# Reordering the head of an attention and expert kernel: biases, scores, x-logits, norms and weight subtractions

## The edit

TensorE runs the first transform before it waits for the biases; the scores of each group are moved ahead of the x-logits, and one of two filler sequences is dropped. VectorE reads the x-logits in PSUM, without ScalarE's copy to SBUF. The steps that split the bias are shared between ScalarE and GpSimd. The norms of the last group go from GpSimd to ScalarE, and of the eight low parts of `w13` GpSimd now makes five and VectorE three, at other places. The first load of x is in two halves. Some VectorE and ScalarE steps change places. Declarations of buffers and semaphores are cut here.

```diff
 END = STEP - (LT - USED)
-SPLITS, DVE_LOW = 8, 2
+SPLITS, EARLY_LOW, POOL_LOW = 8, 2, 5
 W = D + 2
...
-            tokens_in(0)
+            sp.dma_start(x[:, 0:TS, :], x_dram[0][:, 0:TS, :]).then_inc(s_x_half, 16)
+            sp.dma_start(x[:, TS:TG, :], x_dram[0][:, TS:TG, :]).then_inc(s_x[0], 16)
             sp.dma_start(front[:], front_in).then_inc(s_front, 16)
...
-            def scaled_bias():
-
-                pick = bias[:, BIAS["pick"]]
-                pool.wait_ge(s_bias, 16)
-                nc.gpsimd.tensor_scalar(bqkv[:], bias[:, BIAS["bqkv"]], float(S), None, ALU.mult).then_inc(s_bq, 1)
-                pool.wait_ge(s_bq, 1)
-                nc.gpsimd.tensor_copy(b_high[:], bqkv[:]).then_inc(s_bq, 1)
+            def bias_parts():
+
                 pool.wait_ge(s_bq, 2)
-                nc.gpsimd.tensor_tensor(b_rest[:], bqkv[:], b_high[:], ALU.subtract).then_inc(s_bq, 1)
-                pool.wait_ge(s_bq, 3)
-                nc.gpsimd.tensor_copy(b_mid[:], b_rest[:]).then_inc(s_bq, 1)
+                nc.gpsimd.tensor_tensor(b_rest[:], bqkv[:], b_high[:], ALU.subtract).then_inc(s_brest, 1)
+                pool.wait_ge(s_brest, 1)
+                nc.gpsimd.tensor_copy(b_mid[:], b_rest[:]).then_inc(s_bmid, 1)
+                pool.wait_ge(s_bmid, 1)
+                nc.gpsimd.tensor_tensor(b_rest[:], b_rest[:], b_mid[:], ALU.subtract).then_inc(s_brest, 1)
                 pool.wait_ge(s_bq, 4)
-                nc.gpsimd.tensor_tensor(b_rest[:], b_rest[:], b_mid[:], ALU.subtract).then_inc(s_bq, 1)
-                nc.gpsimd.tensor_scalar(b_parts[:], b_high[:], pick[:, 0:1], None, ALU.mult).then_inc(s_bq, 1)
-                nc.gpsimd.tensor_scalar(b_mid[:], b_mid[:], pick[:, 1:2], None, ALU.mult).then_inc(s_bq, 1)
-                pool.wait_ge(s_bq, 7)
-                nc.gpsimd.tensor_tensor(b_parts[:], b_parts[:], b_mid[:], ALU.add).then_inc(s_bq, 1)
-                nc.gpsimd.tensor_scalar(b_low[:], b_rest[:], pick[:, 2:3], None, ALU.mult).then_inc(s_bq, 1)
-                pool.wait_ge(s_bq, 9)
-                nc.gpsimd.tensor_tensor(b_parts[:], b_parts[:], b_low[:], ALU.add).then_inc(s_bq, 1)
-
-            scaled_bias()
+                nc.gpsimd.tensor_tensor(b_parts[:], b_pick[:, 0, :], b_pick[:, 1, :], ALU.add).then_inc(s_bsum, 1)
+                pool.wait_ge(s_bsum, 1)
+                pool.wait_ge(s_bq, 5)
+                nc.gpsimd.tensor_tensor(b_parts[:], b_parts[:], b_pick[:, 2, :], ALU.add).then_inc(s_bsum, 1)
+
+            bias_parts()
             nc.gpsimd.memset(fill[:], 0.0).then_inc(s_fillz, 1)
-            pool.wait_ge(s_fillz, 1)
-            pool.wait_ge(s_back, 16)
-            nc.gpsimd.tensor_copy(fill[:, :, D], pad_row).then_inc(s_fill, 1)
-            nc.gpsimd.tensor_copy(xn2[:, EARLY_TILES:NT, D], token_row).then_inc(s_tokens, 1)
-
             def high_of_w13(c):
...
             norm1(1, TS, TG)
-            for c in range(SPLITS):
+            pool.wait_ge(s_fillz, 1)
+            pool.wait_ge(s_back, 16)
+            nc.gpsimd.tensor_copy(fill[:, :, D], pad_row).then_inc(s_fill, 1)
+            nc.gpsimd.tensor_copy(xn2[:, EARLY_TILES:NT, D], token_row).then_inc(s_tokens, 1)
+            for c in range(EARLY_LOW + 1):
                 high_of_w13(c)
-            for c in range(DVE_LOW, DVE_LOW + 3):
+            pool.wait_ge(s_of, 1)
+            for c in range(EARLY_LOW):
                 low_of_w13(c)
+            for c in range(EARLY_LOW + 1, SPLITS):
+                high_of_w13(c)
             norm1(2, 0, TG)
-            pool.wait_ge(s_x1, 1)
-            for c in range(DVE_LOW + 3, SPLITS):
+            pool.wait_ge(s_of, 2)
+            for c in range(EARLY_LOW, POOL_LOW):
                 low_of_w13(c)
-            norm1(3, 0, TG)
...
+            def bias_picks():
+
+                pick = bias[:, BIAS["pick"]]
+                act.wait_ge(s_bias, 16)
+                nc.scalar.activation(bqkv[:], bias[:, BIAS["bqkv"]], ACT.Copy, scale=float(S)).then_inc(s_bq, 1)
+                nc.scalar.activation(b_high[:], bias[:, BIAS["bqkv"]], ACT.Copy, scale=float(S)).then_inc(s_bq, 1)
+                act.wait_ge(s_bq, 2)
+                nc.scalar.activation(b_pick[:, 0, :], b_high[:], ACT.Copy, scale=pick[:, 0:1]).then_inc(s_bq, 1)
+                act.wait_ge(s_bmid, 1)
+                nc.scalar.activation(b_pick[:, 1, :], b_mid[:], ACT.Copy, scale=pick[:, 1:2]).then_inc(s_bq, 1)
+                act.wait_ge(s_brest, 2)
+                nc.scalar.activation(b_pick[:, 2, :], b_rest[:], ACT.Copy, scale=pick[:, 2:3]).then_inc(s_bq, 1)
+
             def deviations1(part, n):
...
-                act.wait_ge(s_nm1, f + 1)
+                act.wait_ge(s_nm1, min(f + 1, 3))
                 for t in range(first, end):
...
-            def x_logits_out(g):
-                act.wait_ge(s_xlp, g + 1)
-                nc.scalar.activation(xl_[:, g * TG:(g + 1) * TG, :].rearrange("p t e -> p (t e)"),
-                                     x_lg[:, g * TG * E:(g + 1) * TG * E], ACT.Copy).then_inc(s_xlc, 1)
-
             def router_products_out():
...
+            bias_picks()
             deviations1(group(0), 1)
...
             spectrum(0)
-            router_out()
             deviations1(group(1), 2)
...
             exponents(0)
+            router_out()
             spectrum(1)
...
                 load_table(ACT.Sqrt)
+                if f == 1:
+                    norm1(NG - 1, 0, TS)
                 of_out(f)
                 z_out(f)
+                if f == 1:
+                    norm1(NG - 1, TS, TG)
                 if f + 1 < NG:
+                    deviations3(g)
                     spectrum(f + 1)
-                    deviations3(g)
                     norm3(g, 0, 2)
...
                     load_table(ACT.Exp)
-                    x_logits_out(f + 1)
                     norm3(g, TS, TG)
...
+                if g == 0:
+                    hold(s_x_half, 16)
+                    for t in range(TS):
+                        V.bn_stats(st1[:, t, :], x[:, t, :]).then_inc(s_st1, 1)
                 hold(s_x[g], 16)
-                for t in range(g * TG, (g + 1) * TG):
+                for t in range(g * TG + (TS if g == 0 else 0), (g + 1) * TG):
                     V.bn_stats(st1[:, t, :], x[:, t, :]).then_inc(s_st1, 1)
...
-            def centred_weights():
+            def weight_means():
...
                 V.tensor_scalar(bmean[:], bsum[:], -1.0 / D, None, ALU.mult).then_inc(s_centre, 1)
+
+            def centred_weights():
+
                 dve.wait_ge(s_centre, 5)
...
                 dve.wait_ge(s_lgm, g + 1)
-                dve.wait_ge(s_xlc, g + 1)
-                V.tensor_tensor(logits[:], logits[:], xl_[:, g * TG:(g + 1) * TG, :], ALU.add).then_inc(s_lg, 1)
+                dve.wait_ge(s_xlp, g + 1)
+                V.tensor_tensor(logits[:], logits[:], x_lg[:, g * TG * E:(g + 1) * TG * E].rearrange("p (t e) -> p t e", e=E),
+                                ALU.add).then_inc(s_lg, 1)
...
             scales1(1, 2, 2)
-            centred_weights()
-            V.tensor_copy(tri[:], tri_f).then_inc(s_const, 1)
             filtered(0)
...
             negated(0)
+            weight_means()
             total(0)
...
             weighted(0)
-            low_of_w13(0)
+            centred_weights()
             spread(0)
+            V.tensor_copy(tri[:], tri_f).then_inc(s_const, 1)
             stats1(2)
...
             filtered(1)
-            low_of_w13(1)
             moments1(2, NG, 3)
...
                 if not ended:
+                    low_of_w13(POOL_LOW)
                     inverted3(g)
...
                     gaps(g)
+                    for c in range(POOL_LOW + 1, SPLITS):
+                        low_of_w13(c)
                 for r in ended:
...
                 pe.wait_ge(s_xt2[g * TG // RING], 16)
-                at_least(pe, s_xlc, g)
+                at_least(pe, s_lg, g)
                 for t in range(TG):
...
                 if f >= 2:
-                    pe.wait_ge(s_xlc, f)
-                    pe.wait_ge(s_xnp, TG * (f - 2) + TS * (q + 2))
+                    pe.wait_ge(s_lg, f - 1)
+                if f == 3:
+                    pe.wait_ge(s_xn, TG + TS * (q + 1))
+                elif f == 2:
+                    pe.wait_ge(s_xnp, TS * (q + 2))
                 elif f == 1:
...
-            pe.wait_ge(s_bq, 10)
-            pe.wait_ge(s_dc, 2)
-            biases(0)
             pe.wait_ge(s_front, 16)
...
             transform(0, 1)
-            centred_router()
+            pe.wait_ge(s_dc, 2)
+            pe.wait_ge(s_bsum, 2)
+            biases(0)
             projection(0, 0)
             projection(0, 1)
-            transform(1, 0)
             pe.wait_ge(s_const, 3)
             scores(0)
+            transform(1, 0)
+            centred_router()
+            transform(1, 1)
             router_products()
-            transform(1, 1)
             biases(1)
...
             x_logits(0)
```

(34 more changed lines are left out.)

## The computation

```python
def layernorm(x): ...            # (x - mean) / sqrt(var + 1e-5)

x: (8, 512, 128) float32
# attention in the frequency domain, 16 heads of 8
qkv = layernorm(x) @ w_qkv.T + b_qkv
xf  = fft over the 512 positions, the first 64 frequencies kept, times freq_q, freq_k, freq_v
scores = sum over the head's 8 values of real(q_f * conj(k_f))     # the other 448 are 0
out = real(inverse-type transform of softmax(scores over 512) * v_f)
x = x + layernorm(out @ w_out.T + b_out)
# mixture of 8 experts, the best 2 of each token
h = layernorm(x);  logits = h @ router_w
weights = softmax(top2(logits))
y = sum over the 2 experts of weight * ((silu(h @ w1[e]) * (h @ w3[e])) @ w2[e])
x = x + layernorm(y)
```

## Baseline

| quantity | before |
|---|---|
| time, median of 3 runs | 268.1 us (267.69 to 270.45) |
| profiled execution, its own time | 268.14 us |
| span of its profile | 266.3 us |
| granted TensorE clock, mean | 0.859 of full speed |
| busy: TensorE, VectorE, ScalarE, GpSimd | 78%, 62%, 64%, 63% |
| granted clock 0 to 10, 30 to 40, 50 to 60, 80 to 90 us | 1.00, 0.66, 0.56, 0.77 |
| first expert product starts | 86.7 us |

### Profiler output for the unedited kernel

One profiled execution on the slowest core, in us unless ns is written; L12 is line 12 of the kernel. 1 busy time (PEld: TensorE's weight loads), 2 busy tenths in 40 slices (PEclk: granted clock), 3 DMA queues, 4 the chain that ended last, 5 costly groups with the idle time before them and its releaser, 6 DMA issues.

```text
span 266.3 us, 5484 instructions
## 1 busy us (share of the span) xinstructions
PE 206.6 (78%) x1394; PEld 178.0 (67%) x1395; DVE 164.6 (62%) x651; ACT 169.3 (64%) x568; POOL 166.9 (63%) x189
## 2 busy tenths in 40 slices
PE   8489989989983988999999999999999996000000
PEld 8477967968872766888888889898898985000000
DVE  3858569996668795444444456777677442511784
ACT  2255632944946856777777777777777778911673
POOL 8999149677777317777777770277777777770000
PEclk9979867858779599999999999999999999655555
DMA  7999990011321204454544475333433311115922
GB/s 236 418 314 396 393 431 16 25 59 49 101 78 60 69 1 131 129 133 145 171 145 140 138 73 151 89 90 99 122 92 90 98 51 49 50 59 150 329 83 79
DMA packets 42823, 36.84 MB, mean 138 GB/s; under 512 B 8388, under 2 KB 39108, under 8 KB 42295
## 3 DMA queue, kind: packets, MB, share of 16 engines
q1 hardware_dynamic: 38480, 27.76, 33.7%
q0 software_dynamic: 4320, 8.89, 10.5%
q10 hardware_dynamic: 6, 0.01, 0.0%
HBM read 18.81 MB, written 17.83 MB: 138 GB/s over the span
## 4 chain that ended last, share of the span: by engine, by line
PE 64%; DVE 12%; POOL 8%; ACT 7%; issue 4%; DMA 3%; SPq 1%; POOLq 0%; ACTq 0%
PE pair L1557 15%; PE pair L1485 8%; PE pair L1486 8%; PE pair L1487 8%; PE pair L1549 7%; POOL yo L633 4%; PE pair L1464 3%; PE pair L1399 3%; PE pair L1454 3%; PE pair L1367 2%; DMA yb<-yo 2%; DVE x L982 2%; PE pair L1355 1%; ACT squares L659 1%; ACT xn L675 1%
## 5 line engine op out<-in xcount | busy, mean ns | idle before, releaser
L592 POOL DMA_INDIRECT xg<-xn,slots x64 | 61.8, 966 | 30.2 <-issue 18.3
L1557 PEld LDWEIGHTS pair<-w,hidt 128*128 128x128 f32 x348 | 50.5, 190 | 11.7 <-issue 5.7
L1557 PE MATMUL pair<-w,hidt 128*128 x348 | 54.6, 279 | 0.0
L1043 DVE TENSOR_TENSOR hid<-pair,gate 128x256 f32<-128x256 f32 x87 | 36.8, 423 | 18.9 <-ACT gate L714 18.1
L1485 PE MATMUL pair<-w13h,xh 128*128 x87 | 42.6, 490 | 5.8 <-DVE xl L1038 5.7
L714 ACT ACTIVATE gate<-pair 128x256 f32<-128x256 f32 x87 | 33.3, 383 | 21.4 <-PE pair L1487 21.2
L1038 DVE TENSOR_TENSOR xl<-pair,xh 128x128 fp32r<-128x128 f32 x87 | 25.3, 291 | 32.3 <-ACT xh L710 32.1
L633 POOL DMA_INDIRECT yo<-fill,out_rows x39 | 37.5, 961 | 11.9 <-issue 9.8
L1486 PE MATMUL pair<-w13l,xh 128*128 x87 | 35.2, 405 | 0.0
L1487 PE MATMUL pair<-w13h,xl 128*128 x87 | 35.0, 403 | 0.0
L1549 PE MATMUL pair<-front,hid 128*128 128x128 f32 x174 | 33.7, 275 | 1.3 <-DVE hid L1043 1.3
(11 more groups left out here) (179 smaller groups left out, 386.6 us busy)
## 6 DMA issues: line engine op xcount, KB each, us to landing
xe<-xg SPq DMA_DIRECT2D x22, 256.0 KB, 2.8
xg<-zero SPq DMA_DIRECT2D x6, 512.0 KB, 9.3
yg<-ye SPq DMA_DIRECT2D x12, 256.0 KB, 2.5
xg<-fill SPq DMA_DIRECT2D x1, 2600.0 KB, 15.6
x<-in_query SPq DMA_DIRECT2D x4, 512.0 KB, 10.9
w<-in_w SPq DMA_DIRECT2D x1, 2048.0 KB, 13.2
out_x<-x SPq DMA_DIRECT2D x7, 256.0 KB, 3.9
ya<-in_query_t SPq DMA_DIRECT2D x1, 1024.0 KB, 12.7
```

Of the source, the lines that this page charges most:

```text
L592: pool.indirect_dma_start(out=xg[r], out_offset=bass.IndirectOffsetOnAxis(ap=slots[:, i, k:k + 1], axis=0), in_=xn2[:, k, 0:W if r == NB - ...
L1043: V.tensor_tensor(hid[:, k % 2, :], pb[2 + k % 2][:, F:2 * F], gate[:, k % 2, :], ALU.mult).then_inc(s_h, 1)
L1557: ins = T.matmul(pb[6 + k % 2][:, 0:D], hidt[:, k % 2, c * P:(c + 1) * P], w2[:, bass.ds(col + c * D, D)], start=(c == 0), stop=(c == FC - 1))
```

## A guess before measuring

The head, a chain through TensorE, VectorE and ScalarE up to the first expert product, was taken as the bound, its gains reaching the end almost whole: 2.4 + 4.3 - 0.8 + 0.4 - 0.9 - 1.3 = 4.1 us, 268.1 to 264.0 us, range 260.5 to 266.5.

## On the chip

Slower: a run takes 1.9% more time than it did.

The changed kernel took 274.7 us (median of 4 runs, 272.0 to 276.1) against 268.2 us: a ratio of 1.019, with a 95% interval of 1.013 to 1.026. It was forecast to be faster, at 264.0 us, and is slower. In this document a median is of all runs of a kernel, and a ratio leaves out those that lie more than 1.5% above the fastest of their kernel.

What follows compares the result with a forecast made beforehand.

Steps and rivals of the forecast that it cites:

- Start: Head, first transform: run before the biases and starting near 10.1 us, it gains 2.4 us, somewhat less if tokens come late.
- Scores ahead of the x-logits: Head, second pair's scores: VectorE's 4.5 us wait nearly goes, 4.3 us gained; x-logits before the attention product give back 0.8.
- Later rounds: Two later rounds of the head: 0.4 us gained for both, from dropped x-logits copies and earlier deviations.
- the way to the other side: Reordered TensorE work falls to low clock for much of the head, products stretch: 269.5 us; slower by over 1% 0.05.
- Spectrum queued behind the deviations: First round of the loop: the spectrum copy waits behind deviations that wait for VectorE, 0.9 us lost.
- Two w13 subtractions ahead of the last reciprocal: Third round, VectorE: two of three added subtractions stand ahead of the last group's reciprocal, 2 x 0.67 = 1.3 us lost.

## Review

### Why the prediction was wrong

The main cause of the slower time is that the shortened bias work on GpSimd let its fill memset start at 8.0 instead of 12.3 us, on top of VectorE's norms of the first tokens. One of them was held until the memset ended, and the second half of the first transform waited for it. With the memset alone put behind GpSimd's norms the kernel took 270.7 instead of 274.7 us, 4.0 of the 6.5 us lost, and the first attention product came at 20.2 us instead of 25.3 us (23.4 us in two other executions with the same start, 22.1 us in the kernel before). Even so it was not faster than the kernel before (268.5 us). The Trainium skill, "SBUF — State Buffer", section "Who interferes with whom", says that VectorE's `tensor_scalar` can run in a mode that takes the port pair shared with GpSimd, and that whoever comes second is blocked for the whole instruction. By that rule the trace agrees: the `tensor_scalar` norms (3.6 instead of 0.34 us) and, at the memset's other place, the scaling of the attention (2.18 instead of 0.27 us) stood still to the end of the memset, which had started first.

The second cause is the clock. Up to the first expert product TensorE's granted clock was at 0.50 for 53 us instead of 32 us, and over the eight profiled kernels that product came, by and large, the later the more there was of it (28 us of half clock: 84.4 us; 33 us: 86.8 us; 46 us: 91.1 us; 53 us: 94.5 us). At the start it fell at 10.9 us in the changed kernel, after TensorE had stood idle for 2.8 us. With more filler products in that time it stayed at 1.00 to 18.8 us, and the first scores came at 18.4 instead of 20.4 us; with the memset later they came at 16.3 us. So up to the scores, by one profile of each, the half clock cost 2.0 us and the held norm 2.1 us. In the later rounds the changed kernel was at half clock for 13.1 us of each and took 19.9 us. In two kernels that were changed at the start alone, one of these two rounds, with the same 2.3 us wait before the x-logits, was at half clock for only 7 us and took 17.2 us; there the x-logits took 1.9 instead of 3.4 to 3.6 us. The order of the queue costs little at a like clock: 17.2 us against 16.8 us in the kernel before, whose round 2 also had 7 us at half clock.

Why the clock was low for so long in the later rounds is not shown. The wait before the x-logits alone does not explain it. In one execution the clock stayed at 1.00 through the wait and for 2.0 us after it. In the kernel before it fell at 51.2 us, and TensorE had then been busy without a gap for 10.4 us (the first two figures behind the colon pair are the length and TensorE's busy time):

```profile
40.77:51.20 10.43, 10.43 (x78) 9.24 (x77) 9.91 (x39) 5.88 (x25) 8.54 (x13) 0.84 0.02 8
```

With 32 filler products before the scores of rounds 2 and 3 the kernel took 270.9 us, 3.8 us less, though the runs overlap. The two changed kernels with this filler had at most 8.1 us of half clock in all four of these rounds, the five changed kernels without it in only three of ten. The Trainium skill, "TensorE: Matmul & The Clock Gate", section "What's actually happening", has the clock set by how busy TensorE has been. At the start the trace agrees, with the fall at 10.9 us after 2.8 us of idle time; the fall at 51.2 us in the kernel before is one that idle time does not explain.

Point by point:

- Start, said to gain 2.4 us (its own figures, 12.4 and 10.1 us, give 2.3) because the transform no longer waits for the biases: this step failed. The first half of the transform did start 2.2 us sooner, at 10.69 us, but the second half only at 13.15 us, and the first attention product came 3.2 us later (1.3 us later in two other executions of the same start). With the memset moved it came 1.9 us sooner than in the kernel before. The sum took the tokens as ready at 10.1 us and did not ask what GpSimd would do with the time it was given. It also let a half of the second pair's transform slip between the first scores and the attention product unpriced: scores to attention went from 2.2 to 4.9 us, with both halves of that transform there and at half clock (2.08 and 1.92 us instead of 1.16 each).
- Scores ahead of the x-logits, said to gain 4.3 us less 0.8: borne out in its size. The first to the second attention product went from 15.9 to 12.0 us, 3.8 us gained against 3.5; with the x-logits put back behind, it took 11.3 us, so they cost about 0.7 us. Some of the gain may be luck: the half clock in this stretch went from 6.8 to 2.6 us.
- Later rounds, said to gain 0.4 us: this step failed too. They took 19.9 us each instead of 16.8 and 17.9, 5.1 us lost. The queue order accounts for about 0.4 us of a round at a like clock; the rest came with 13.1 us at half clock in each instead of 7.0 and 10.1. The prediction priced these rounds as if the clock stayed as it was. It named the low clock only as the way to the other side, at 269.5 us, and gave slower by over 1% a chance of 0.05.
- Spectrum queued behind the deviations, said to lose 0.9 us: it lost nothing. The deviations came at 43.4 us, and the spectrum, at 44.96 us, waited for the transform.
- Two w13 subtractions ahead of the last reciprocal, said to lose 1.3 us: right, 1.28 us.
- The last stretch lost 1.9 us more, which the sum did not have: from the last attention product to the deviation of the last group it took 9.5 us instead of 7.7. The clock was at 0.50 for nearly all of it (0.53 on the mean), and the same products took 1.25, 1.27 and 3.78 us instead of 0.70, 0.73 and 3.40 us. This stretch took 9.5 us in every variant, and in every one the clock in it was 0.50 to 0.54.

By the stages of the two profiled executions: +3.2 - 3.8 + 3.1 + 2.0 + 1.9 + 1.3 = 7.7 us.

What stays open: what exactly lets the clock fall and rise in the later rounds, and whether the new wait or the new order there makes the long stretches at half clock more frequent or only moved them in these executions. In every kernel the clock also fell after stretches in which TensorE was busy nearly all the time. Rounds 2 and 3 took either 17 to 18 or 20 us from kernel to kernel even where nothing in them was changed, which is why one profile of such a kernel does not measure a change of 2 us. One kernel's runs follow their mean clock: the changed one took 272.0 us at 0.848 and 276.0 us at 0.825; with the memset later it took 267.6 us at 0.859 and 275.0 us at 0.832.

### What to carry to other kernels

When work is taken off an engine, look at what stands next in its queue and what will run beside it then: here a 4.4 us memset on GpSimd moved 4.3 us forward onto VectorE's critical `tensor_scalar` operations and turned a gain of 1.9 us at the start into a loss of 3.2 us. Before a longer stretch is put down to the order of a queue, compare how long the clock was low in it: here one and the same round took 17.2 or 19.9 us, with 7 or 13 us at half clock. Filler in TensorE's waits is worth a trial, and it takes several runs and profiles to tell what it brings. Subtractions or copies that nobody waits for belong ahead of a wait that is already there, not behind it.

### What the runs showed of the hardware

- A GpSimd memset of 128x5200 f32 (4.4 us) held a single VectorE `tensor_scalar` of 128x128 for 3.6 us (0.34 us with the memset moved), and made a small one of 32x128 take 2.18 instead of 0.27 us. VectorE's bn_stats (0.28 us each) and small `tensor_tensor` operations (0.17 us each) ran beside the same memset in the kernel before at the lengths that they have elsewhere.
- A VectorE `tensor_tensor` of 128x8 took 0.88 instead of 0.17 us beside a GpSimd `tensor_tensor` of 0.92 us (at 6.2 us of the changed kernel).
- With additional matmuls that nobody reads, 64 in all, a kernel's median was 3.8 us lower, 270.9 against 274.7 us, with runs that overlap.
- TensorE ran at half clock from 51.8 to 65.5 us of the changed kernel, though it was busy for 12.19 of the 12.7 us from 52.0 us on.
- The clock fell to 0.50 at 51.2 us of the kernel before, after 10.4 us in which TensorE was never idle; with the memset later it stayed at 1.00 through an idle stretch of 2.3 us (63.8 to 66.0 us).
